# One stream for the first two attention layers, and a memory stage that begins with two combined batches

### What does this kernel compute?

```python
x = x + _L0_attn_ref(_layernorm(x), ...)              # heads 16, |i-j| <= 64, softmax, Wd, bd
x = x + _L0_xattn_ref(_layernorm(x), ctx_1024, ...)   # keys and values from ctx, mask, softmax
x = x + _L0_ffn_ref(_layernorm(x), ...)               # 8 experts, top 2, capacity 256 rows each
x = x + _L1_attn_ref(_layernorm(x), ...)              # _rmsnorm(seq, g), then the memory
x = x + _L1_xattn_ref(ctx_1024, ctx_1024, _layernorm(x), ...)
x = x + _L1_ffn_ref(_layernorm(x), ...)

def _L0_ffn_ref(x, router_w, w1, w2, bias):
    ...
    for k in range(TOP_K):
        y = _dispatch_compute(xf, top_experts[:, k].astype(jnp.int32), w1, w2, capacity)
        out = out + y * expert_weights[:, k][:, None]
    return out.reshape(sl, bs, hs) + bias

def _rmsnorm(x, g=None):
    y = x * jax.lax.rsqrt(jnp.mean(x * x, axis=-1, keepdims=True) + EPS)
    return y * g if g is not None else y
```

### What was edited?

The first two attention layers become one list of slots over 16 batches. Weight transposes and their copies go one to a batch into the first layer's slots, the mask and the two biases into later slots, the clearing transfers two pairs to a batch. The second layer's norm is made in two groups of four batches on VectorE alone, by a bit-trick start and three Newton steps. In the experts, the output of each is copied and scattered in two halves, each as soon as it is ready. The memory stage starts when two batches are combined; the other six are combined, and their statistics and norm made, between VectorE's steps of the first memory batch. Gathered rows land in buffers of their own, the three memsets go to GpSimd, and the fold of the output weights goes to the end of the first batch. The last attention layer uses the same functions with a list of eight batches.

```diff
-        got = [arena[:, lo:lo + 4096].rearrange("p (c t d) -> p c t d", c=TOPK, t=NT // 2) for lo in (8216, 0)]
+        def got(b, c):
+            if b < 4:
+                return ((Wq, Wk), (Wv, Wo))[b % 2][c][b // 2][:]
+            if b < 6:
+                return psums[:, 4 * (b - 4) + 2 * c:4 * (b - 4) + 2 * c + 2, :]
+            if b == 6:
+                return (qT, kT)[c][:]
+            return ctxT[:] if c == 0 else masked[:].rearrange("p r j s -> p (r j s)").bitcast(F32).rearrange("p (j d) -> p j d", j=TJ)
...
+        NORM = (0, 1, 4)
+        STREAM = {0: 2 * B, 2: B}
+        GROUPS = ((0, B // 2), (B // 2, B))
+        NROOT = 4 + 9
+        TURNED = (0, 1, 2, 3, 7, 4, 5, 6)
+        def slots(first):
+            return range(-26, H * STREAM[first] + 24)
+        def due(first, s, offset):
             t = (s - offset) // H
-            return t if (s - offset) % H == 0 and 0 <= t < B else None
-        def attention_dve(dve, L, n, cols, mask):
-            norm_dve(dve, n)
-            base = B * L
-            def normalise_tokens(b):
-                wait_past(dve, s_xT, B * n + b)
+            return B * first + t if (s - offset) % H == 0 and 0 <= t < STREAM[first] else None
...
+            def moments(n, u):
+                lo, hi = (TJ * b for b in GROUPS[u])
+                dve.wait_ge(s_bst, NT * n + hi)
+                for t in range(lo, hi):
+                    nc.vector.bn_aggr(mv[:, t, :], stats[:, t, :]).then_inc(s_agg, 1)
+                dve.wait_ge(s_agg, NT * n + hi)
+            def group_root(u, part):
+                lo, hi = (TJ * b for b in GROUPS[u])
+                done = [0]
+                def rlink(engine_op, *args):
+                    done[0] += 1
+                    if (done[0] - 1) // 5 == part:
+                        engine_op(*args).then_inc(s_gr, 1)
+                        dve.wait_ge(s_gr, NROOT * u + done[0])
+                I32 = mybir.dt.int32
+                v, r, t_, h = (x[:, lo:hi] for x in (var_eps, rstd, newton, std))
+                rlink(nc.vector.tensor_scalar, v, mv[:, lo:hi, 1], LN_EPS, None, ALU.add)
+                rlink(nc.vector.tensor_scalar, r.bitcast(I32), v.bitcast(I32), 1, None, ALU.logical_shift_right)
+                rlink(nc.vector.tensor_scalar, r.bitcast(I32), r.bitcast(I32), -1.0, float(0x5F3759DF), ALU.mult, ALU.add)
+                rlink(nc.vector.tensor_scalar, h, v, -0.5, None, ALU.mult)
+                for _ in range(3):
+                    rlink(nc.vector.tensor_tensor, t_, r, r, ALU.mult)
+                    rlink(nc.vector.tensor_tensor, t_, t_, h, ALU.mult)
+                    rlink(nc.vector.scalar_tensor_tensor, r, t_, 1.5, r, ALU.add, ALU.mult)
+                assert done[0] == NROOT
...
+                if (g := due(first, s, 8)) in (4, 5):
+                    output_bias_scaled(dve, g - 3, ctxT)
+                if (g := due(first, s, 16)) in (4, 5):
+                    output_bias_added(dve, g - 3, bank[6])
+                for u in range(len(GROUPS)):
+                    done_at = GROUPS[u][1] - 1
+                    if due(first, s, 24) == done_at:
+                        moments(1, u)
+                    for part in range(3):
+                        if due(first, s, 25 + part) == done_at:
+                            group_root(u, part)
...
+            def clear_rows(c):
+                if c == 0:
+                    sp.wait_ge(s_zero, 2)
+                sp.dma_start(xe_rows.rearrange("(h p q) d -> h p q d", h=16, p=P)[c], zeros).then_inc(s_zd, 16)
+                sp.dma_start(out_rows.rearrange("(h p q) d -> h p q d", h=16, p=P)[c], zeros[:, :, 0:D]).then_inc(s_oz, 16)
...
+                for u in range(2):
+                    if (g := due(first, s, 7 + 4 * u)) is not None and g < B:
+                        clear_rows(2 * g + u)
...
+            def turn_weights(g):
+                if g == 0:
+                    pe.wait_ge(s_raw, 16 * 8)
+                pe.wait_ge(s_shc, HEADS * g + 2)
+                for k in range(DH):
+                    for m in range(DH):
+                        last = nc.tensor.transpose(bank[7][:, k * D + m * P:k * D + (m + 1) * P],
+                                                   raw[:, TURNED[g], m, k * P:(k + 1) * P], ident[:])
+                last.then_inc(s_wt, 1)
+            def turn_mask(g):
+                pe.wait_ge(s_kc, DH * (g + 3))
+                for k in range(TJ):
+                    for j in range(TJ):
+                        last = nc.tensor.matmul(bank[6][:, k * S + j * P:k * S + (j + 1) * P], kmask[:, j, k * P:(k + 1) * P], identb[:],
+                                                start=True, stop=True)
+                last.then_inc(s_mkt, 1)
...
+                if (g := due(first, s, 1)) is not None and g < B:
+                    turn_weights(g)
+                if due(first, s, 15) == 1:
+                    turn_mask(1)
+                if (g := due(first, s, 15)) in (4, 5):
+                    pe.wait_ge(s_kc, DH * (g + 3))
+                    spread_bias(pe, g - 3, ctxT, bank[6])
...
+            def copy_weights(g):
+                act.wait_ge(s_wt, g + 1)
+                w = TURNED[g]
+                dst, raw_ = (Wq, Wk, Wv, Wo)[w % 4][1 + w // 4], bank[7][:].rearrange("p (k n) -> p k n", k=DH)
+                if w % 4 < 2:
+                    permute(dst[:], raw_, nc.scalar.copy).then_inc(s_wtc, 1)
+                else:
+                    nc.scalar.copy(dst[:], raw_).then_inc(s_wtc, 1)
...
+        EARLY = 2
+        def add_choice(dve, b, c):
+            if c == 0:
+                dve.wait_ge(s_ga[b], 16 * TOPK)
+                dve.wait_ge(s_xb, B * (BIASED[2] + 1))
+            else:
+                dve.wait_ge(s_cb, TJ * (b + 1))
+            for j in range(TJ):
+                t = b * TJ + j
+                nc.vector.scalar_tensor_tensor(X[:, t, :], got(b, c)[:, j, :], weight[:, c, t:t + 1], X[:, t, :],
+                                               ALU.mult, ALU.add).then_inc((s_cb, s_half)[c], 1)
+        def combined_stats(dve, b):
+            dve.wait_ge(s_half, TJ * (b + 1))
+            nc.vector.nop().then_inc(s_res, 1)
+            residual_stats(dve, b, 2)
...
-                    dve.wait_ge(s_ey, at(i, 2, r + 1))
                     wait_past(dve, s_st[r], at(i, 64, 0))
                     for c in range(2):
+                        dve.wait_ge((s_ey0, s_ey)[c], at(i, 2, r + 1))
                         nc.vector.tensor_copy(ye[:, r, 2 * c:2 * c + 2, :].rearrange("p c d -> p (c d)"), bank[4 + c][:]).then_inc(s_eyc, 1)
             copy_rows(0, 0)
             nc.vector.tensor_tensor(X[:], X[:], ffn_bias[:].unsqueeze(1).broadcast_to([P, NT, D]), ALU.add).then_inc(s_xb, B)
             each(dve, pair, E // 2 - 1)
             pair(E // 2 - 1, True)
-            memory_combine_dve(dve)
-            for b in range(B):
-                dve.wait_ge(s_ga[b], 16 * TOPK)
-                dve.wait_ge(s_xb, B * (BIASED[n] + 1))
+            for b in range(EARLY):
                 for c in range(TOPK):
-                    if c:
-                        dve.wait_ge(s_cb, at(b, TJ, TJ))
-                    for j in range(TJ):
-                        t = b * TJ + j
-                        nc.vector.scalar_tensor_tensor(X[:, t, :], got[b // 4][:, c, t % (NT // 2), :], weight[:, c, t:t + 1], X[:, t, :],
-                                                       ALU.mult, ALU.add).then_inc((s_cb, s_half)[c], 1)
-                dve.wait_ge(s_half, at(b, TJ, TJ))
-                nc.vector.nop().then_inc(s_res, 1)
-                residual_stats(dve, b, n)
+                    add_choice(dve, b, c)
+                combined_stats(dve, b)
...
                 pool.wait_ge(s_idx, TOPK * (e + 1))
-                pool.wait_ge(s_eyc, 2 * (e + 1))
                 for c in range(4):
+                    if c % 2 == 0:
+                        pool.wait_ge(s_eyc, 2 * e + c // 2 + 1)
...
-                    last.then_inc(s_ey, 1)
+                        if c % 2:
+                            last.then_inc((s_ey0, s_ey)[c // 2], 1)
...
+            def moments_and_root(u, part=None):
+                lo, hi = ((0, TJ * EARLY), (TJ * EARLY, NT))[u]
+                if part in (None, 0):
+                    dve.wait_ge(s_bst, NT * n + hi)
+                    for t in range(lo, hi):
+                        nc.vector.bn_aggr(mv[:, t, :], stats[:, t, :]).then_inc(s_agg, 1)
+                    dve.wait_ge(s_agg, NT * n + hi)
+                done = [0]
+                def rlink(engine_op, *args):
+                    done[0] += 1
+                    if part is None or (done[0] - 1) // 5 == part:
+                        engine_op(*args).then_inc(s_rn, 1)
+                        dve.wait_ge(s_rn, 13 * u + done[0])
+                I32 = mybir.dt.int32
+                v, r, t_, h = (x[:, lo:hi] for x in (var_eps, rstd, newton, std))
```

(209 more changed lines are left out.)

222 lines of the change are left out of this document (81 added, 141 removed).

### What did one profiled run look like?

How to read it: one execution, slowest core, us unless ns; L and a number is a source line. 1 busy time by engine, 2 the same in 40 slices (tenths; PEclk the granted TensorE clock), 3 DMA queues, 4 the chain that set the end, 5 groups by cost and what they waited for, 6 DMA issues and landing times.

```text
span 1910.7 us, 31366 instructions
## 1 busy us (share of the span) xinstructions
PE 1610.7 (84%) x10379; PEld 1234.3 (65%) x10409; DVE 964.6 (50%) x3121; ACT 699.5 (37%) x1678; POOL 556.4 (29%) x779
## 2 busy tenths in 40 slices
PE   2899866999851999964999999999997588885999
PEld 1566544666451667643998889889886355544788
DVE  2688825888761000025444344344352478874444
ACT  2455433555430121111443333333342355553322
POOL 4466523555515011111111111111100356552000
PEclk9899978999965999986999999999997799996999
DMA  5222433222402132341000000000000423210000
GB/s 142 71 65 65 129 118 78 64 64 66 123 17 84 63 132 93 105 141 51 1 1 1 2 1 1 1 2 1 1 1 1 104 75 79 70 39 1 11 16 16
DMA packets 139975, 100.15 MB, mean 52 GB/s; under 512 B 21671, under 2 KB 133348, under 8 KB 139569
## 3 DMA queue, kind: packets, MB, share of 16 engines
q1 hardware_dynamic: 132544, 89.93, 16.8%
q0 software_dynamic: 3072, 7.45, 1.0%
q10 hardware_dynamic: 4208, 0.86, 0.2%
HBM read 42.11 MB, written 18.91 MB: 32 GB/s over the span
## 4 chain that ended last, share of the span: by engine, by line
PE 69%; DVE 10%; issue 7%; ACT 5%; POOL 3%; DMA 3%; SPq 2%; ACTq 1%; DVEq 0%; POOLq 0%
PE bank L974 6%; PE bank L986 6%; PE bank L1306 4%; PE bank L511 4%; PE bank L1609 3%; PE bank L1619 3%; PE bank L605 3%; PE bank L1369 3%; PE bank L1401 3%; PE bank L624 3%; PE bank L549 3%; PE bank L1344 2%; PE bank L563 2%; DVE inverse L380 2%; SPq L461 2%
## 5 line engine op out<-in xcount | busy, mean ns | idle before, releaser
L432 POOL TENSOR_TENSOR psums<-arena 128x256 f32<-128x256 f32 x384 | 281.6, 742 | 256.0 <-ACT arena L712 252.4
L712 ACT ACTIVATE arena<-bank 128x512 f32<-128x512 f32 (+1 forms) x384 | 210.6, 562 | 279.8 <-PE bank L563 258.2
L549 PE MATMUL bank<-arena 96*128 96x256 bf16 (+1 forms) x768 | 146.1, 275 | 56.4 <-DMA arena<-q_part 33.1
L1264 POOL TENSOR_TENSOR arena<-arena,ones 128x256 f32<-128x256 f32 x64 | 46.5, 726 | 452.5 <-ACT arena L1492 452.4
L563 PE MATMUL bank<-arena 98*128 98x256 bf16 (+1 forms) x768 | 142.1, 266 | 2.5 <-ACT arena L712 0.6
L549 PEld LDWEIGHTS bank<-arena 96*128 96x128 bf16 x768 | 55.8, 99 | 133.1 <-DMA arena<-q_part 35.8
L1306 PE MATMUL bank<-ctxs,arena 128*128 128x256 f32 (+1 forms) x512 | 120.5, 360 | 0.1
L362 DVE CUSTOM_DVE_ANT_0 masked<-bank,kmask 128x256 bf16<-128x256 f32 x256 | 95.7, 418 | 41.2 <-PE bank L549 40.8
L974 PE MATMUL bank<-oT,arena 128*128 128x512 f32 x256 | 113.3, 601 | 1.0 <-ACT oT L1003 1.0
L986 PE MATMUL bank<-arena 128*128 128x256 f32 x512 | 112.6, 380 | 0.7 <-ACT arena L1010 0.7
L1135 DVE TENSOR_TENSOR arena<-bank,C 128x192 f32<-128x192 f32 x128 | 45.6, 356 | 125.7 <-PE bank L1332 122.5
(11 more groups left out here) (305 smaller groups left out, 3543.3 us busy)
## 6 DMA issues: line engine op xcount, KB each, us to landing
arena<-k_part SPq DMA_DIRECT2D x288, 64.0 KB, 2.4
arena<-q_part SPq DMA_DIRECT2D x288, 64.0 KB, 2.4
arena<-in_L_ffn_w SPq DMA_DIRECT2D x16, 1024.0 KB, 7.9
xe_rows<-arena SPq DMA_DIRECT2D x16, 257.0 KB, 5.6
arena<-xe_rows SPq DMA_DIRECT2D x16, 257.0 KB, 8.8
out_rows<-arena SPq DMA_DIRECT2D x4, 1024.0 KB, 11.2
ctxs<-in_ctx SPq DMA_DIRECT2D x16, 256.0 KB, 3.5
arena<-out_rows SPq DMA_DIRECT2D x16, 256.0 KB, 5.8
```

Of the source, the lines that this page charges most:

```text
L432: nc.gpsimd.tensor_tensor(psums[:, i % 8, :], probsT[:, i % 8, 0, :], probsT[:, i % 8, 1, :], ALU.add).then_inc(s_ps, 1)
L549: last = nc.tensor.matmul(bank[i % 2][:, j * cols:(j + 1) * cols], qS[0:STACK, g % 2, head_of(i), j * P:(j + 1) * P], kS[0:STACK, g % 2, h ...
L712: nc.scalar.activation(to, frm, ACT.Exp).then_inc(s_ex, 1)
```

### What were the times without the change?

| what | value |
|---|---|
| measured, median of 3 runs | 1913.34 us |
| profiled execution, span | 1910.7 us |
| PE busy | 1610.7 us (84%) |
| PEld (weight loads) busy | 1234.3 us (65%) |
| DVE busy | 964.6 us (50%) |
| ACT busy | 699.5 us (37%) |
| POOL busy | 556.4 us (29%) |
| share of the chain that ended last: PE / DVE / issue / ACT | 69% / 10% / 7% / 5% |

### What did the forecast say?

TensorE was taken to bound both the second attention layer (76.0 of 80 us busy) and the memory stage (57.8 of 58). First seam minus 29 us, second minus 20, sum minus 49: 1864 us, range 1849 to 1881.

### Faster or slower?

Change in run time: -2.6%.

The kernel after takes 1862.74 us (median of 4 runs, 1860.82 to 1866.19) against 1913.05 us before (median of 4, 1909.64 to 1917.75). The ratio is 0.9737, with a 95% interval of 0.9715 to 0.9758. The sum forecast was 1864 us.

What follows compares the result with a forecast made beforehand.

Steps and rivals of the forecast that it cites:

- TensorE's idle time and low clock at the seam come back: Between the first two attention layers, 247 to 300 us: one stream gives back 28 us, net minus 29 us.
- thin slots around it: Slots either side of 247 to 300 us, where one pipeline runs out and the next fills: 5 us more gained.
- The term that was mis-sized in sign: the clearing transfers: First attention layer: clears now share queues with the head stacks, counted within a 4 us loss with VectorE's added work.
- VectorE has root chains and biases to slip in: 4 us lost: Attention layers: VectorE, busy 67.5 of 80 us, takes two root chains and two biases; 4 us lost, clears included.
- the way to a slower kernel that the forecast named: First layer: clears, weight copies and root chains stretch 128 slots by 0.45 us, 58 us, giving 1922 us; slower 0.02.
- The first memory tokens come 24 us earlier: Experts to memory stage: first normalised tokens near 861.3 instead of 885.2 us, 24 us earlier.
- 4 us of waits in the first memory batch: First memory batch: six other batches, 15.6 us, go into VectorE's 33 us free; 4 us of TensorE waits allowed.
- the first seam: Between the first two attention layers: TensorE's idle time and low clock recovered, less moved work, net minus 29 us.
- the second: From expert copies to first memory tokens: 24 us earlier, less 4 us of TensorE waits, net minus 20 us.

### Why was the prediction right, and which of its terms were off?

- **The main cause.** The gain of 50.3 us (1913.05 to 1862.74) comes for the most part from running one attention layer's drain under the next one's fill. With all the moved work kept in its slots but the one list of 16 batches cut in two lists of eight, the kernel took 1892.7 us, 28.5 us more than after. The clearing transfers, moved alone, gave 8 us. The kernel before with the attention half of the change alone took 1875.9 us against 1914.8 us; the memory half gave the other 11 us.
- **"TensorE's idle time and low clock at the seam come back": held, and the size was low.** The forecast read 53 us with 32.3 us busy at a clock of 0.74, took 28 us from it, added 5 us for thin slots around it and allowed 4 us of loss: net 29 us. In the traces the second attention layer ends 37.4 us earlier. It splits thus: 30.0 us from the overlap (525.1 us with two lists, 495.1 with one), 7.5 us from the clears (532.5 before, 525.1 with the clears alone moved), and nothing, net, from moving weights, mask, biases and norm by itself: with the clears alone moved and with everything moved but two lists, the second layer ends at the same 525.1 us. The timed runs leave it some 2 us, by an estimate: the two differ by 13.6 us by their ratios, and the memory half is 11 of them. The move was needed all the same, since the second layer cannot start under the first before its weights are turned.
- **The term that was mis-sized in sign: the clearing transfers.** They were put down as a loss, as they now share the queues with the head stacks. With only them moved, and cut smaller, the kernel before took 1907.0 us instead of 1914.8. In one block behind the first layer they had taken a DMA share of 0.66 over its last 47 us, and TensorE waited 3.3 and 2.8 us for two transfers of shift rows; spread and in smaller pieces, they let the same work pass in 36 us, with 1.3 us of such a wait. The shift rows are issued by ScalarE and the clears by SyncE. That they hold each other up all the same agrees with the Trainium skill, "DMA: Bandwidth & Descriptors", section "Issuing engines are not separate DMA queues": transfers started by different engines interleave on the same 16 DMA engines.
- **"VectorE has root chains and biases to slip in: 4 us lost": the loss was larger, and only in part VectorE's.** With the work in the slots and two lists, the first layer ends at 266.8 us, against 256.4 with the clears alone moved. Of these 10.4 us, 4.4 are there at the first batch's residual (102.0 against 97.6 us), before any root or moved bias. Up to there TensorE's wait for the head stacks of the second batch is 3.4 us where it was 0.2 (why is open), and its weight transposes wait 2.4 us for ScalarE's shift rows; for VectorE's row maxima it waits 2.2 us less. From there to the end of the layer TensorE waits 10.3 us for VectorE, no more than the 11.2 with the clears alone, and the transposes another 5.3 us for ScalarE (last fence of this section). VectorE was near full in the fifth batch, which took 28.4 us: it was busy for 25.8 of them. Its neighbour, the sixth, took 26.5 us, where a batch took 24.7 before. In return the second layer's first tokens follow 4.8 us after the last residual (266.8 to 271.6), not 15 us (256.4 to 271.5). Ten microseconds out of the seam, ten into the slots. Spread over the layer's 128 slots that is 0.08 us a slot; the way to a slower kernel that the forecast named needed 0.45.
- **"The first memory tokens come 24 us earlier": held.** From the last attention residual it was 352.7 us before and 330.4 us after, 22.3 us less. With all eight batches combined first it was 346.4 us: 16.0 us of the gain are the six batches taken off the path, and the remaining 6.3 us are the earlier scatters (2.1 us: from the last copy of expert rows to the first batch's additions it was 11.8 us, 844.2 to 856.1, and is 9.7 us), the shorter norm (1.1 us: 5.0 us before, 3.9 with all eight combined first) and the memsets (2.8 us). The forecast had 3 us for the scatters.
- **"4 us of waits in the first memory batch": held there, missed behind it.** The batch grew by 5.1 us. VectorE's adds stand ahead of steps that TensorE needs: the head between the copies at 864.11 and 872.11 us below takes 8.0 us where it took 7.3. Not every head is longer: of the seven steps from copy to copy, three are as before (8.0, 8.1 and 8.2 us) and four grew, by 0.7, 1.6, 0.9 and 2.1 us. The last is not the adds but the fold of the output weights, 2.2 us of VectorE in the last head, for which TensorE waits 1.9 us; with no batch left to interleave that wait is still there. The adds, statistics and root cost the other 3 us. The forecast closed the account there, yet the memory stage gave back 4.6 us more in the later batches, 4.4 of them in the two that follow the start of a pass of its loop (76.5 and 76.4 us, where they were 75.2 and 73.3). At the start of each pass VectorE stands still with nothing to wait for; in the kernel after it does so twice, and TensorE's wait is 4.1 and 3.8 us, where it was 2.8 and 2.2 us before. With all eight batches combined first it stands still once, and the seven later batches take 455.0 us, not 461.2. So of the 13 us that the interleaving saves up to the end of the first batch (16.0 less 3.1), 6.3 are lost behind it, by these two traces.
- **What made the total so close.** In good part luck. In the traces the first seam gave 8 us more than forecast, the second 2 us less, the memory stage took 6 us more, and in the profiled execution the two last layers took 3.8 us more with the same work, at a span that is the longest of its four runs. The sum of the forecast was 49 us; the traces differ by 46.2 us and the medians by 50.3. The mechanism, idle time and low clock at two seams, held; the sizes of its terms were off by up to 8 us in both directions. What lengthens the last two layers is open: they take 431.1 us in the two other kernels with one list of 16 batches and 428.2 to 428.3 in the kernels with two, so it is not this execution alone.

VectorE in the first memory batch of the kernel after (timeline, with one head's adds between its own steps):

```profile
864.11 0.42 DVE L1338 COPY arena<-bank 128x256 f32<-128x256 f32 x1 [1.33 <-PE bank L1510]
864.45 0.87 DVE L964 SCALAR_TENSOR_TENSOR X<-psums,weight,X 128x256 f32<-128x256 f32 x2
865.24 0.41 DVE L1377 SCALAR_TENSOR_TENSOR arena<-arena,bank 128x256 f32<-128x256 f32 x1
...
867.39 0.74 DVE L295 BATCH_NORM_STATS2 stats<-X 128x6 f32<-128x256 f32 x2
868.05 0.86 DVE L964 SCALAR_TENSOR_TENSOR X<-qT,weight,X 128x256 f32<-128x256 f32 x2
869.64 0.36 DVE L1282 TENSOR_TENSOR arena<-bank,C 128x192 f32<-128x192 f32 x1 [0.73 <-PE bank L1498]
...
872.11 0.42 DVE L1338 COPY arena<-bank 128x256 f32<-128x256 f32 x1 [1.33 <-PE bank L1510]
```

The adds (L964) come in pairs of 0.87 us, one pair ahead of the step that forms the hidden gradient (L1377), the other with the statistics ahead of the weighting (L1282).

TensorE's three largest waits with two lists, from 102 to 267 us (us in total, times, longest; L727 are the weight transposes):

```profile
PE bank L716 <- DVE oT L448: 5.7, 7, 2.3
PE bank L727 <- ACT shift_rows L827: 5.3, 6, 1.2
PE bank L637 <- DVE row_top L427: 3.6, 6, 1.1
```

### What carries over to other kernels?

Where two pipelined stages follow each other, price the seam as drain plus fill, with the clock, and not as the work that stands between them: here the overlap was worth 30 us, and moving the work between them into the slots was worth nothing by itself, as it cost there what it had cost in the seam. It was the condition for the overlap. Bulk transfers behind a stage do better in its slots, in small pieces, where small transfers of other queues still have to land (8 us here). Taking three quarters of a serial combination off the path (16 us) at the price of interleaving it (3 us) pays because TensorE bounds the stage and VectorE has time to spare there; by the timed runs, with what the loop behind it lost, 8 to 10 us were left.

### What did the runs show of the hardware that was not expected?

**Standstills at the start of a loop pass.** VectorE after (first fence) and with all eight batches combined first (second fence), at the first boundary between two passes of the memory loop:

```profile
1042.62 0.75 DVE L295 BATCH_NORM_STATS2 stats<-X  x2 [0.16 <-DVE X L1328]
1046.17 0.73 DVE L1276 TENSOR_SCALAR xn<-X,mv,rstd 128x256 f32 x2 [2.80 <-issue]
1048.33 0.42 DVE L1291 COPY arena<-bank 128x256 f32<-128x256 f32 x1 [1.42 <-issue]
```

```profile
1052.47 0.76 DVE L295 BATCH_NORM_STATS2 stats<-X  x2 [0.15 <-DVE X L1328]
1056.03 0.74 DVE L1276 TENSOR_SCALAR xn<-X,mv,rstd 128x256 f32 x2 [2.80 <-issue]
1056.68 0.42 DVE L1291 COPY arena<-bank 128x256 f32<-128x256 f32 x1
```

Every kernel stands still for 2.8 to 3.1 us here (3.00 before). The kernel after stands still a second time, for 1.42 us, as does the one with two lists (1.62 us), and with all eight batches combined first, where the loop's instructions are the same and only what lies ahead of the loop differs, it does not: TensorE waits 2.2 us there instead of 4.1. From 1040 to 1049 us the DMA engines of the kernel after carry nothing but four transfers on queues of the kind instruction (0.04 MB), and those of the kernel before, over the same boundary from 1095 to 1104 us, three (0.03 MB). This agrees with the Trainium skill, "Runtime: NRT & Kernel Launch", section "Instruction fetch mechanics", by which a taken branch to code that is no longer at hand forces a fetch of it, in blocks. That the second gap comes from where the loop lies in such blocks was not tried and stays open.

**A wait can cost the clock too.** These are 12 us of the kernel after from its second boundary, and 12 us of the kernel before from the same one:

```profile
1189.00:1201.00 12.00, 8.18 (x39) 7.20 (x39) 3.86 (x12) 2.14 (x6) 0.72 (x1) 0.86 0.01 3
```

```profile
1242.00:1254.00 12.00, 9.65 (x59) 8.49 (x58) 6.12 (x21) 3.54 (x11) 0.72 (x1) 1.00 0.01 3
```

TensorE had waited 3.8 us in the first and 2.2 us in the second; in the first the granted clock fell to its lower level, 1.2 GHz, for a part of the stretch (mean 0.86), in the second it stayed at 2.4 GHz. In the one stretch 39 matmuls ran, in the other 59. A batch with both the wait and the dip took 76.4 us (1188.8 to 1265.2), one with the shorter wait and no dip 73.3 us, one without either 70.5 us.

The length of the wait does not decide it. With all eight batches combined first TensorE waited 2.2 us at the first boundary and 2.3 at the second:

```profile
1051.60:1063.60 12.00, 9.61 (x49) 8.64 (x49) 4.99 (x16) 3.10 (x11) 0.72 (x1) 0.86 0.01 3
1197.00:1209.00 12.00, 9.41 (x57) 8.24 (x56) 5.90 (x20) 3.54 (x11) 0.72 (x1) 1.00 0.01 3
```

The clock fell in the first and held in the second, and the batches took 75.0 and 73.5 us, so the dip cost about 1.5 us in this one pair.
